# Softmax attention: a step's product of probabilities and values as two blocks of 256 columns

**Profiler page.** The page is one execution under the profiler, slowest core; times in us unless marked ns, Lnnn a source line. Parts: engine busy times, 40 slices in busy tenths (PEclk is TensorE's granted clock), DMA queues, the critical chain, the costliest instruction groups (busy, mean ns, idle before and its releaser), DMA issues. The chain is left out here.

```text
span 661.6 us, 9451 instructions; the slowest of 8 cores (658.7 to 662.0 us)
## 1 busy us (share of the span) xinstructions
PE 544.0 (82%) x3310; PEld 245.8 (37%) x3310; DVE 456.3 (69%) x934; ACT 357.2 (54%) x538; POOL 195.1 (29%) x207
## 2 busy tenths in 40 slices
PE   1588879779989999999986489889697849889956
PEld 1334445532422122222231335445354534333335
DVE  3479997766679999999922468998676543562234
ACT  1655543335567777777777144533274504477625
POOL 1107765240015532132233000782055540000004
PEclk9699999887969999999999889999899958999979
DMA  8560000000000000000000000000000000000000
GB/s 241 190 196 1 1 0 1 0 25 11 9 1 10 1 1 2 2 0 1 1 2 0 1 1 1 0 1 1 1 1 1 0 2 0 0 17 1 1 1 17
DMA packets 8275, 12.36 MB, mean 19 GB/s; under 512 B 3700, under 2 KB 6324, under 8 KB 7972
## 3 DMA queue, kind: packets, MB, share of 16 engines
q1 hardware_dynamic: 7700, 11.24, 5.4%
q10 hardware_dynamic: 528, 0.52, 0.3%
HBM read 11.43 MB, written 0.26 MB: 18 GB/s over the span
## 5 line engine op out<-in xcount | busy, mean ns | idle before, releaser
L1497 ACT ACTIVATE pt<-banks 128x1024 f32<-128x1024 f32 x128 | 124.1, 1022 | 39.0 <-PE banks L1376 38.9
L1526 DVE TENSOR_REDUCE maxima<-banks 128x1 f32<-128x512 f32 x208 | 129.6, 678 | 3.2 <-PE banks L1363 3.0
L1363 PE MATMUL banks<-k_stack,q_stack 48*128 48x512 f16 x232 | 76.8, 400 | 10.5 <-DVE q_stack L1303 3.0
L613 PE MATMUL banks<-x_high,w 128*128 128x512 f16 x208 | 81.7, 393 | 3.7 <-DVE moe_s L698 3.7
L613 PE MATMUL banks<-x_low,w 128*128 128x512 f16 x208 | 81.4, 392 | 0.0
L1389 PE MATMUL banks<-pt,v_aug 128*32 128x512 f32 x512 | 69.6, 616 | 5.7 <-POOL pt L1634 4.6
L635 PE MATMUL banks<-w,moe_h_halves 128*128 128x256 bf16 x416 | 55.4, 277 | 16.3 <-DVE moe_h_halves L703 13.1
L1376 PE MATMUL banks<-q_stack,k_stack 58*128 58x512 f16 x256 | 67.8, 393 | 0.7 <-ACT pt L1497 0.6
L680 ACT ACTIVATE moe_s<-banks 128x512 f32<-128x512 f32 x52 | 30.8, 596 | 49.6 <-PE banks L613 49.5
L1363 PEld LDWEIGHTS banks<-k_stack,q_stack 48*128 48x128 f16 x232 | 17.9, 94 | 102.4 <-DVE maxima L1526 87.4
L1634 POOL TENSOR_TENSOR pt<-pt,mask_factor 128x512 f32<-128x512 f32 x32 | 40.5, 1267 | 44.7 <-ACT pt L1497 44.7
(11 more groups left out here) (324 smaller groups left out, 927.5 us busy)
## 6 DMA issues: line engine op xcount, KB each, us to landing
w<-in_w SPq DMA_DIRECT2D x3, 832.0 KB, 10.8
w_gate_up<-in_w_gate_up SPq DMA_DIRECT2D x1, 2048.0 KB, 8.0
q_stack<-max_rows SPq DMA_DIRECT2D x128, 0.5 KB
w_proj<-in_w_proj SPq DMA_DIRECT2D x1, 1024.0 KB, 11.0
x<-in_x ACTq DMA_DIRECT2D x1, 512.0 KB, 7.4
x<-in_x SPq DMA_DIRECT2D x1, 512.0 KB, 6.8
wqk<-in_wqk SPq DMA_DIRECT2D x1, 512.0 KB, 9.5
copies<-in_copies SPq DMA_DIRECT2D x1, 512.0 KB, 6.4
```

The source lines that it names most:

```text
L613: mm = pe.matmul(PS[:, bank, :], w[:, d, cols], src[:, d, n * CH:(n + 1) * CH], start=(d == 0 and q == 0), stop=(d == 1 and q == 1))
L1363: pe.matmul(take("max", a), QS[rows, p, j * P:(j + 1) * P], keys, start=True, stop=True).then_inc(a_ready, 1)
L1497: act.activation(PT[:, r % 2, heads, :], PS[:, heads, :], ACT.Exp).then_inc(exp_done, 1)
L1526: dve.tensor_reduce(M[:, p, cols_at(TPC * e + j, 1), half], PS[:, RING["max", a][0], :], X_AX, ALU.max).then_inc(max_done, 1)
```

**Old kernel.**

- median of 3 runs: 667.0 us (666.01 to 668.38)
- profiled execution: 665.0 us, span on the page 661.6 us
- TensorE busy: 544.0 us (82%)
- VectorE busy: 456.3 us (69%)
- ScalarE busy: 357.2 us (54%)
- GpSimd busy: 195.1 us (29%)

**Reference program.**

```python
scores = jnp.einsum('btkgd,bskd->bkgts', qg, k) * scale
mask = jnp.tril(jnp.ones((T, T), dtype=scores.dtype))
scores = scores + mask[None, None, None]
p = jax.nn.softmax(scores, axis=-1)
out = jnp.einsum('bkgts,bskd->btkgd', p, v).reshape(B, T, C)
return out @ wo.T + bo
```

**Modification.** The product of a step is issued in two parts, each with the four heads and 256 of the 512 queries. The first part stands behind the first pair of scores and its slots, the second behind the second pair. The waits (exponentials, mask, values, the bank of sums) stand ahead of the first part; the second signals that the product is done. Only the first part of the first step of a sum carries the start flag.

```diff
-                def pv(r):
+                def pv(r, part):
                     ev, st = r // ST, r % ST
-                    pe.wait_ge(exp_done, 2 * r + 2)
-                    if own[r]:
-                        pe.wait_ge(masked, sum(own[:r + 1]))
...
+                    queries = cols_at(part * CH // 2, CH // 2)
+                    if part == 0:
+                        pe.wait_ge(exp_done, 2 * r + 2)
+                        if own[r]:
+                            pe.wait_ge(masked, sum(own[:r + 1]))
...
                     for g in range(GRP):
-                        mm = pe.matmul(PO[32 * g:32 * g + 32, :], VA[:, ev % NKV, st, :], PT[:, r % 2, g, :],
-                                       start=(st == 0), stop=True, skip_group_check=True)
-                    mm.then_inc(pv_done, 1)
+                        mm = pe.matmul(PO[32 * g:32 * g + 32, queries], VA[:, ev % NKV, st, :], PT[:, r % 2, g, queries],
+                                       start=(st == 0 and part == 0), stop=True, skip_group_check=True)
+                    if part:
+                        mm.then_inc(pv_done, 1)
...
                         if a + 1 < NSLOTS:
                             maxima(a + 1)
-                    if r:
-                        pv(r - 1)
+                        if r:
+                            pv(r - 1, pair)
...
-                pv(STEPS - 1)
+                for part in range(2):
+                    pv(STEPS - 1, part)
```

More of the change, by code:

```diff
@@ L1377, in score @@
                               start=True, stop=True).then_inc(score_ready, 1)
-                def pv(r):
+                def pv(r, part):
                     ev, st = r // ST, r % ST
-                    pe.wait_ge(exp_done, 2 * r + 2)
-                    if own[r]:
-                        pe.wait_ge(masked, sum(own[:r + 1]))
[L1384 to L1387, removed]
+                    queries = cols_at(part * CH // 2, CH // 2)
[3 more added lines that the diff above has]
+                            pe.wait_ge(masked, sum(own[:r + 1]))
+                        if r == 0:
+                            pe.wait_ge(v_stored, NKV)
+                        if st == 0 and ev:
+                            pe.wait_ge(os_ready, ev)
                     for g in range(GRP):
-                        mm = pe.matmul(PO[32 * g:32 * g + 32, :], VA[:, ev % NKV, st, :], PT[:, r % 2, g, :],
-                                       start=(st == 0), stop=True, skip_group_check=True)
-                    mm.then_inc(pv_done, 1)
+                        mm = pe.matmul(PO[32 * g:32 * g + 32, queries], VA[:, ev % NKV, st, :], PT[:, r % 2, g, queries],
+                                       start=(st == 0 and part == 0), stop=True, skip_group_check=True)
+                    if part:
+                        mm.then_inc(pv_done, 1)
                 def turn_o(ev):
```

**Effect.** Change in run time: +4.2%.

The changed kernel takes 695.59 us (693.92 to 705.16) against 666.56 us: a ratio of 1.0422, with a 95% interval from 1.0391 to 1.0454. That is 29 us slower. The run at 705.16 us was a slow one, in which the cores of one die take longer, and the ratio leaves it out.

A forecast was written before the change was run, and what follows sets the result against it. The prediction took VectorE's reductions to set the pace in steps with maxima, about 2.5 us each, and a 3.6 us ring to set masked steps. Ring loss of 24.5 us less 1 gave about +23: 690 us, range 680 to 700.

The forecast's parts named there:

- The ring: In masked steps: mask, half product, second pair's scores, exponential and next mask wait on each other, 3.6 us from mask to mask.
- The path: In the masked runs: all the ring's loss lies on the path, as VectorE starves and has no slack to catch up.
- What the ring costs: Over the eight runs of four masked steps: about 1.1 us lost a step, some 3.5 us a run, +24.5 us in sum.
- The five full runs: Five of the eight runs of four masked steps: together they lose 17 us.
- the two without maxima: Two runs of masked steps that have no maxima: they lose 2 and 3.5 us.
- the first run: First run of four masked steps, whose steps are already longer: it loses 2 us.
- what the split gives back: In steps without a mask: the split can return at most VectorE's few idle microseconds, counted as 1 us.
- The way to no change: Mask ends before the first pair is issued, so the ring never closes: 665 us; chance within 0.3% was 0.04.

**Why the prediction was right in direction and range, and where its terms missed.**

The main cause of the 29 us is one wait that moved. The product of probabilities and values waits for a mask on GpSimd in 32 of the 64 steps. With the first half of the product ahead of the second pair's scores, the mask, that half, the scores and the exponential wait on each other in turn, and the next mask waits on that exponential. With the half that needs no mask put first, and nothing else altered, the kernel took 660.67 us instead of 695.59: the wait for the mask, and not the split, is the whole loss.

- **The ring.** It was forecast at 3.6 us from mask to mask and measured 3.73, against 2.48 to 2.79 in the middle runs of masked steps before. The small excess is the half product, 0.58 us where 0.5 was put, though half of a step's share, 69.6 us over 64, is 0.54; the exponential, which runs as a call of its own at 1.02 us where half of a back-to-back pair had been read (0.97); and 0.14 us to release TensorE where 0.1 was put. With the mask cut to two heads, 0.54 us shorter, the ring became 0.54 us shorter and the kernel took 675.5 us.
- **The path.** That VectorE would starve and not catch up was right: its idle time ahead of the maxima went from 3.2 to 24.2 us.
- **What the ring costs.** The eight runs of four masked steps were to lose 24.5 us. From each run's first mask to its last they took 64.7 us on core 1 before and 90.5 after, so they lost 25.8. The five full runs lost 16.9 where 17 were forecast, the two without maxima 1.6 and 3.9 where it was 2 and 3.5, and the first run 3.4 where it was 2.
- **The mis-sized term: what the split gives back.** It was put at 1 us, with the reason that steps without a mask can win no more than VectorE's few idle microseconds (3.2 in all). It is larger: with the mask out of the ring the loop took 163.1 us, 6.5 less than before, and the kernel came out 5 us faster, not equal. In a stretch of 20 us VectorE was busy 19.96 instead of 19.59 us, and its 208 reductions took 126.7 us in all instead of 129.6. So VectorE's work was not the fixed floor that the term took it for. A likely reason is that two blocks of 0.58 us apart hold back the next slot less than one of 1 us does; no run tests this by itself, and why the reductions were recorded shorter stays open.
- **Where the gain went.** In the changed kernel the steps without a mask are also 2.39 us apart instead of 2.49, but little is left of it: the stretches between the runs took 105.6 us against 105.0 before, 0.6 more where 1 less was forecast, and 101.6 with the mask out of the ring. Counted from that kernel, the ring cost 33 us and not 24.5, and the split gave back 6.5 and not 1. That the net in the loop, 26.4 us, came so near the 23 forecast is in part luck: it is the difference of two terms that are both too small when counted so.
- **Not in the sum: the clock.** TensorE stayed at half its clock for longer in the first run of masked steps, and fell to it again in the last; behind the loop that cost up to another 3 us. Both are told below.
- **The way to no change.** It asked for a mask that ends before the first pair is issued. In the kernel before a mask starts at 313.36 us and the next step's first slot, ahead of its scores, at 313.37, and the mask takes 1.26 us; so the condition could not hold. What does avoid the ring is to give the first place to columns that need no mask.

The split alone was neutral: with both halves behind the second pair the kernel took 665.8 us, a ratio of 1.0008.

**What to carry to other kernels.**

Before moving an instruction forward on an in-order engine, list its waits and follow each back: if the wait leads to something that the instructions now behind it feed, a ring closes, and its period is the sum of the latencies (3.73 us here, with VectorE busy for two thirds of the whole span), whatever the engines' busy shares say. Read the period as the distance between two starts of the slowest member, and compare it with the step of the engine that has set the pace. If a block is split, put the part with the fewest waits first, and hang each wait on the part that needs it: here that was the difference between 4.2% slower and 0.8% faster.

**What the runs showed of the hardware that was not expected.**

A ring of waits can lower TensorE's clock and so lengthen itself. The changed kernel kept a granted clock of 1.00 from 204 us, late in its first run of masked steps, to the last run of masked steps, which has no slots, and lost it there. Windows of core 1 (stretch and its length; busy time of PE, PEld, DVE, ACT, POOL; granted clock):

```profile
380.00:382.00 2.00, 1.85 (x20) 0.54 (x20) 0.16 (x1) 1.07 (x2) 0.01 (x1) 1.00 0.00 0
382.00:384.00 2.00, 0.31 (x10) 0.19 (x8) 0.00 (x0) 1.12 (x2) 1.26 (x1) 1.00 0.00 0
384.00:386.00 2.00, 2.00 (x20) 0.35 (x12) 0.00 (x0) 1.02 (x1) 0.18 (x1) 0.68 0.00 0
386.00:388.00 2.00, 0.89 (x10) 0.23 (x8) 0.00 (x0) 1.02 (x1) 1.08 (x1) 0.50 0.00 0
```

TensorE waited 1.69 us of the stretch from 382 to 384 us, mostly for a mask, and from 386 us on ran at half its clock, 1.2 instead of 2.4 GHz. The output projection behind the loop met that clock. From the last mask to the sum of the next layer's routing scores the trace shows 19.95 us before (361.99 to 381.94) and 23.20 after (390.02 to 413.22) on this core. The kernel before lost the clock too, but only 14 us behind its last mask (granted 0.52 from 376 to 386 us). With the half that needs no mask put first, the clock was still 1.00 behind the last mask, from 356.5 to 360 us. That the waits bring the clock down is read from these comparisons; no run changes the clock alone.

The start of the loop shows the same on core 1. Both kernels enter it at half the clock (granted 0.50 from 192 to 196 us). From 200 to 204 us the kernel before has 1.00 and VectorE busy for all 4.00 us; the changed one still has 0.52, and VectorE is busy for 1.98. This is a likely reason that the first run of masked steps lost more than forecast: 3.4 us on this core, and 5.1 on core 7 (13.73 us against 8.59), where half the clock lasted beyond 208 us.

With the whole product behind the first pair the same happened inside the loop, where the product took 1.94 instead of 1.06 us and the masks were 5.45 instead of 4.15 us apart. The Trainium skill, page "TensorE: Matmul & The Clock Gate", section "Part 1: The HAM clock gate", describes two levels of 1.2 and 2.4 GHz, set by how busy the engine has lately been; the rows agree on the two levels, with a product of 1.06 us at a granted clock of 1.00 and of 1.94 us at 0.50.
